# Three moves in a fused attention and feed-forward kernel: a head's first value product one key tile later, key sums added up before the row sums, and one operand sum behind two totals

## The diff under test

In the loop over key tiles, the value product of a head's tile 0 is no longer issued in step 1 but in step 2, ahead of that of tile 1. VectorE adds the two half sums of a head into one tile at the end of the tree (a fold more, 15 instead of 14), and `row_sums` does 8 products from one tile instead of 16 from two. The last token sum of a group (`token_sum(n, 3)`) stood at the end of the piece before; it now stands in the group's first piece, behind its first two totals.

```diff
                 def row_sums(h):
-                    e.wait_ge(s_tree, 14 * (h + 1))
+                    e.wait_ge(s_tree, 15 * (h + 1))
...
-                    f0 = 2 * (h % 2)
-                    for f in range(2):
-                        src = R[f0 + f].ap().rearrange("p (q s) -> p s q", s=8)
-                        for s in range(8):
-                            last = e.matmul(bank(7)[:, s:s + 1], src[:, s, :], sb_ones[:, 0:1],
-                                            start=(f == 0 and s == 0), stop=(f == 1 and s == 7))
+                    src = R[2 * (h % 2)].ap().rearrange("p (q s) -> p s q", s=8)
+                    for s in range(8):
+                        last = e.matmul(bank(7)[:, s:s + 1], src[:, s, :], sb_ones[:, 0:1], start=(s == 0), stop=(s == 7))
                     last.then_inc(s_rs, 1)
...
                     if t == 10 and h >= 1:
                         row_sums(h - 1)
-                    if m >= 1:
+
+                    if t == 2:
+                        values(m - 2)
+                    if m >= 1 and t != 1:
                         values(m - 1)
...
                     for w in range(2):
                         total(w, 0, 2)
+                    if n > 0 and d == FIRST[POS[n]]:
+                        e.wait_ge(s_mm, PM * d)
+                        token_sum(n, 3)
...
                     if ahead:
                         last_weights(c + 1)
-                    if group_ends:
-                        e.wait_ge(s_mm, PM * (d + 1))
-                        token_sum(n + 1, 3)
...
                             fold(f, ra)
+                            if i == 15:
+                                fold(f0, f1)
```

## The program it belongs to

```python
def layer(x):                                   # x: (2, 4096, 2048) f32
    a = layernorm(x)
    q, k, v = a @ wq.T + bq, a @ wk.T + bk, a @ wv.T + bv      # 16 heads of 128
    p = exp(q k^T / sqrt(128) - max)            # per head, 4096 keys
    attn = (p @ v) / sum(p)                     # the four ring steps see the same keys
    x = x + layernorm(attn @ wo.T + bo)
    b = layernorm(x)
    h = silu(b @ W1.T) * (b @ W3.T)             # 8192 wide
    h = fwht(h) / sqrt(8192)                    # Walsh-Hadamard transform
    return x + layernorm(h @ W2.T)
```

## The kernel as it stood

| what | value |
|---|---|
| median of the runs | 2860.68 us |
| the profiled execution, its own time | 2884.7 us |
| its span, slowest core (core 3) | 2883.2 us, granted TensorE clock 0.981 |
| its fastest core (core 0) | 2848.6 us, granted TensorE clock 0.993 |
| TensorE matmul busy | 2784.0 us (97%), 15072 instructions |
| VectorE busy | 1681.0 us (58%), 2449 instructions |
| ScalarE busy | 1097.6 us (38%), 1654 instructions |

### One profiled run, no edit

How to read it: one execution, slowest core, us unless ns; L and a number is a source line. 1 busy time by engine, 2 the same in 40 slices (tenths; PEclk the granted TensorE clock), 3 DMA queues, 4 the chain that set the end, 5 groups by cost and what they waited for, 6 DMA issues and landing times.

```text
span 2883.2 us, 45989 instructions; the slowest of 8 cores (2848.6 to 2883.2 us)
## 1 busy us (share of the span) xinstructions
PE 2784.0 (97%) x15072; PEld 1444.6 (50%) x15072; DVE 1681.0 (58%) x2449; ACT 1097.6 (38%) x1654; POOL 69.7 (2%) x132
## 2 busy tenths in 40 slices
PE   6999999999999999999999999999999999999997
PEld 5556766666844444444344344444444444444443
DVE  6556455554366666666666656665675767433444
ACT  3323222232288888888922322333333321000003
POOL 0000000000000000000100000000000000000000
PEclk9999999999999999999988899999999999999998
DMA  8977697765445455322553656686665674745458
GB/s 206 232 154 173 159 214 202 194 178 172 118 107 110 96 118 106 96 67 70 158 125 118 130 88 96 107 160 103 117 121 88 130 141 146 162 94 114 75 131 264
DMA packets 75523, 392.14 MB, mean 136 GB/s; under 512 B 9376, under 2 KB 9376, under 8 KB 50080
## 3 DMA queue, kind: packets, MB, share of 16 engines
q0 software_dynamic: 19200, 178.79, 36.9%
q1 hardware_dynamic: 56096, 210.41, 23.3%
HBM read 462.51 MB, written 96.53 MB: 194 GB/s over the span
## 4 chain that ended last, share of the span: by engine, by line
PE 86%; DVE 5%; DMA 4%; issue 3%; ACT 2%; DVEq 0%; SPq 0%; ACTq 0%; POOLq 0%
PE ps L874 27%; PE ps L677 22%; PE ps L949 13%; PE ps L742 6%; PE ps L812 6%; PE ps L781 5%; PE ps L836 4%; ACT P L1076 2%; PE ps L621 1%; DVE R L1397 1%; DMA xe<-x_all 1%; PE ps L884 1%; PE ps L641 1%; DMA raw<-wvb 1%; DMA raw<-wkb 1%
## 5 line engine op out<-in xcount | busy, mean ns | idle before, releaser
L1076 ACT ACTIVATE P<-ps 128x1024 bf16<-128x1024 f32 x512 | 520.0, 1026 | 106.0 <-PE ps L742 63.9
L874 PE MATMUL ps<-YB,uraw 128*128 128x512 bf16 x1488 | 331.9, 380 | 0.0
L812 PE MATMUL ps<-P,VB 128*128 128x512 bf16 x1024 | 304.4, 379 | 14.4 <-DVE Oun L1371 13.0
L1137 ACT COPY us<-ps 128x512 f32<-128x512 f32 x192 | 112.6, 587 | 449.4 <-PE ps L874 449.4
L1032 ACT COPY sc<-ps 128x256 f32<-128x256 f32 (+1 forms) x258 | 112.8, 437 | 435.0 <-PE ps L677 401.8
L1397 DVE TENSOR_TENSOR R<-P,P 128x1024 bf16<-128x1024 bf16 x256 | 176.7, 691 | 172.4 <-ACT P L1076 165.3
L1535 DVE TENSOR_TENSOR us<-ps,us 128x512 f32<-128x512 f32 x192 | 131.1, 690 | 213.6 <-ACT us L1137 114.9
L874 PE MATMUL ps<-YT,uS 128*128 128x512 bf16 x1024 | 234.8, 383 | 3.0 <-DVE YT L1455 3.0
L874 PEld LDWEIGHTS ps<-YB,uraw 128*128 128x128 bf16 x1488 | 145.8, 98 | 176.1 <-issue 2.5
L742 PE MATMUL ps<-QT,km 128*128 128x512 bf16 x768 | 228.1, 379 | 4.3 <-ACT P L1076 2.7
L949 PE MATMUL ps<-comb,hs 128*128 128x512 bf16 x896 | 223.1, 379 | 1.3 <-ACT hs L1127 1.3
(11 more groups left out here) (167 smaller groups left out, 3903.5 us busy)
## 6 DMA issues: line engine op xcount, KB each, us to landing
uraw<-w POOLq DMA_DIRECT2D x31, 2048.0 KB, 16.8
xf<-x_all SPq DMA_DIRECT2D x28, 1024.0 KB, 10.4
draw<-w2b POOLq DMA_DIRECT2D x13, 2048.0 KB, 15.9
raw<-wvb POOLq DMA_DIRECT2D x11, 2048.0 KB, 16.6
vd<-stg SPq DMA_DIRECT2D x16, 1024.0 KB, 16.0
VB<-vd SPq DMA_DIRECT2D x16, 1024.0 KB, 10.5
raw<-wkb POOLq DMA_DIRECT2D x6, 2048.0 KB, 19.3
kd<-stg SPq DMA_DIRECT2D x12, 1024.0 KB, 10.6
```

What stands on the lines that cost most here:

```text
L812: last = e.matmul(bank(4 + hh), VB[h % 2][:, t * 128:(t + 1) * 128], P[m % 4][:, hh * 512:(hh + 1) * 512], start=(t == 0), stop=(t == TAU ...
L874: last = e.matmul(bank(b), left, token_part(p, YB, YT, kj, 0, 512), start=(p in ("P1", "P2", "P7") and kj == 0), stop=(kj == 7), skip_grou ...
L1076: e.activation(P[m % 4][:, :], ps[m % 2][:, :], AF.Exp, bias=EXP_SHIFT, scale=EXP_SCALE).then_inc(s_exp, 1)
```

## Measured

Run time went down by 0.78%.

The changed kernel took 2839.78 us (median of 4 runs, 2835.48 to 2842.86 us), the kernel before 2860.27 us (median of 4, 2859.72 to 2864.23 us). The ratio is 0.9922, 95% interval 0.9907 to 0.9937, so it is faster by 0.8%, or 20.5 us by the medians (18 to 27 us by the interval).

The account below looks back on a forecast made before the run. The prediction took TensorE to bound the kernel in both stages touched, and summed 6 (group starts) + 8 (head boundaries) + 6 (row sums) = 20 us, from 2860.7 to about 2841 us, between 2831 and 2854 us.

Parts of the forecast that it names:

- group starts: Start of token groups: with the token sum behind the totals, TensorE's waits on them go; 5 to 7 us, say 6.
- head boundaries: Attention, between heads: nearly all of 13.0 us in 14 waits on VectorE's bank copy goes; net 8 us.
- row sums: End of each head: eight products instead of sixteen save 0.46 us, in 13 or 14 calls where TensorE bounds; 6 us.
- allowance of 0.2 to 0.3 us a head: Behind the bank copy: the additional fold delays the next pair sum and projection total; 3 to 4 us in all.
- follow ScalarE, so they gain little: Heads 14 and 15 in attention: no woven work, paced by ScalarE, so little gain; no size given.
- costs nothing: Group start on VectorE: the token sum, 2.28 us, is read much later by P4, so behind the totals it is free.
- the two other group starts: Group starts besides group 3: should be most of the 5.6 us in three waits for keys, longest 2.2 us.
- The other side, a lower clock for a denser TensorE: Whole kernel: fewer TensorE gaps, clock 0.008 lower, gain lost, about 2867 us; slower by over 0.2% given 0.03.

## Review

### Why the prediction was right, and where its steps missed

The forecast was 2841 us (2831 to 2854 us), as 6 us from the group starts, 8 us from the head boundaries and 6 us from the row sums. The kernel took 2839.78 us against 2860.27 us. All three moves brought something, and the waits named were there. That the total came within 1.3 us is luck, though: one term was about 3 us too low, one 1 us too low and one 4 us too high.

**The main cause.** Attention lost 18.5 us of 614.1 us (first to last bank copy, core 0), and the fourth group's start 2.2 us: 20.7 us, against 20.5 us by the medians (18 to 27 us by the interval). The largest part is that the first value product of a head was put one key tile later: with this alone, attention took 601.4 us, 12.7 us less, and the ratio to the kernel before was 0.996 (0.9944 to 0.9976).

**Head boundaries, forecast 8 us, measured 11.3 us: 12.7 us for the late product alone, less 1.4 us that the additional fold cost in the whole change.** The mechanism was right: the copy of the value bank takes 0.68 us and starts late, and the in-order TensorE stood for it in every woven head (a head that also does a slice of the next heads' projections). With one step of scores and woven products in front, the first value product starts 0.34 us after the matmul before it in place of 1.21 us, and a woven head fell by 0.86 us. Two sizes were off. The first is the allowance of 0.2 to 0.3 us a head, 3 to 4 us in all, for the fold. With the folds and the shorter row sums alone a woven head went from 41.86 to 41.38 us, all of what eight products cost: the fold was free. Together with the late product it cost 0.05 us in each of 13 woven heads, because the product that needs the delayed projection total now comes earlier (957.14 us, the total being done at 957.00 us) and starts 0.49 us after the pair before it, where the pace is 0.43 us. The second is that heads 14 and 15 "follow ScalarE, so they gain little". At a boundary ScalarE itself waits for scores that stand behind the value product: its second tile of exponentials from the start of the copy on began 2.27 us after that start in the kernel before, and 0.99 us after it with the late product alone. These two heads fell by 0.63 and 0.73 us with the late product alone. In the whole change the fold took about 0.3 us back in each.

On the Trainium skill's page "Perfetto Trace Analysis", the section "Matmuls" advises that independent groups rotate through PSUM banks, so that the evacuation of one overlaps the next one's matmuls. The traces agree with the aim (a woven head is 0.86 us shorter when the copy is overlapped). Here the overlap came from other work put in front, not from another bank.

**Row sums, forecast 6 us, measured 7.2 us alone.** Sixteen products took 0.92 us, so eight should save 0.46 us, and a woven head fell by 0.48 us. The forecast counted 13 or 14 heads; heads 14 and 15 gained as well, 0.48 and 0.59 us, so all 15 between the first copy and the last did.

**Group starts, forecast 6 us, measured 2.2 us.** The step that failed is the claim that the token sum behind the totals "costs nothing", so that the waits at "the two other group starts" would become gain as at the fourth group. All three waits of 2.2 us ahead of P7, the first product that needs the total, did go. At the fourth group nothing else waits for VectorE, and its first piece fell from 26.53 to 24.33 us. At the second and third, VectorE still did the 2.28 us token sum ahead of the layer norms of the next rows, whose end was unmoved, and TensorE met the lost time at the transposes: 5.9 us in two waits, 2.93 us each. The first piece of the second group stayed at 29.21 us. With the token sum put behind those norms as well, it took 27.01 us and that wait was 0.73 us, so VectorE's order was the cause.

**The other side, a lower clock for a denser TensorE,** did not come: the mean granted clock of a core was 0.989 to 0.994 in the four executions of the changed kernel, and 0.990 to 0.994 in ten of the kernel before. The 0.981 from which the forecast priced it belongs to one execution of 2884.7 us, and on that core the clock was low mainly from 1440 to 1600 us (0.85, against 0.97 on core 0), not in attention (1.00 on both). The price itself is slightly off: 35 us for 0.012 makes 23 us for 0.008, which from 2841 us gives 2864 us and not 2867 us.

### What to carry to other kernels

When an instruction on an in-order engine waits for another engine, first look for work that is ready and can stand in front of it; one step of four ready products here made each woven head 0.86 us shorter. Before counting a removed wait as gain, follow the engine that caused it to its next product: an operation moved behind one consumer, but still ahead of a second, only hands the wait on. An operation that is free alone can cost something once another change brings its consumer forward (the fold: nothing alone, 1.4 us with both). And measure each part of a change alone, since a right total can hide wrong terms (11.3 us for 8, 2.2 us for 6).

### What the runs showed of the hardware

The wait at a group's start is often followed by a fall of the granted clock. This is TensorE on core 3 after, in four stretches around the wait of 2.93 us (us, busy time and matmuls, granted clock, DMA share, GB/s):

```profile
262.00:270.00 8.00, 8.00 (x38) 1.00 0.87 191
270.00:274.00 4.00, 1.07 (x12) 0.96 0.38 148
274.00:278.00 4.00, 4.00 (x19) 0.62 0.84 256
278.00:284.00 6.00, 6.00 (x42) 1.00 0.44 183
```

After a stretch in which TensorE was busy for 1.07 of 4 us, the clock averaged 0.62 over the next 4 us: in part of them it was at 1.2 instead of 2.4 GHz. Sixteen products of 512 columns took 4.78 us there, and the same sixteen 3.62 us at clock 1.00 in the kernel with the token sum behind the norms (core 1). The two rows, the changed kernel's first:

```profile
274.73 4.78 PE L677 MATMUL ps<-XB,Sw 128*128 128x512 bf16 x16
```

```profile
273.03 3.62 PE L677 MATMUL ps<-XB,Sw 128*128 128x512 bf16 x16
```

The Trainium skill's page "TensorE: Matmul & The Clock Gate", section "Part 1: The HAM clock gate", names these two states and ties them to how busy the engine has lately been; the stretches above agree (0.62 right after 1.07 us busy in 4).

What it costs: in the changed kernel the second group's first piece took 29.21 us where the clock held and 30.63 to 30.88 us where it fell. The fall came with a wait of 2.93 us in 13 of 24 such pieces (the changed kernel and the one with only the token sum moved, second and third group, six cores each). It came with a wait of 2.20 us in 23 of 54 (the kernel before, the one with only the late value product and the one with only the shorter row sums, all three groups), and where the longest wait was 0.73 us or none (the fourth group with the sum moved, and all groups with it behind the norms) in 0 of 30. So it was waits, not density, that went with a lower clock here. At the fourth group the change also spared some cores a fall: there 26.53 us, or 28.16 to 28.22 us on the three of six cores where the clock fell, became 24.33 us on all. Summed over the three groups, the mean of the six cores went from 86.50 to 84.36 us, 2.1 us less. What decides whether a given wait is followed by a fall was not tried.
